# Second norms taken after the selection, chunk by chunk, with the scale on ScalarE; squares on ScalarE; router weight applied in the selected addition

### Which function is being tuned?

```
x = x + two_branch_gnn(layernorm(x), x2, adj)       # both branches multiply by adj
z = layernorm(x)
w = z @ wr + br                                     # router weight of each row
sel = the 2047 rows of largest w
x = x + where(row in sel, w * (gelu(z @ w1 + b1) @ w2 + b2), 0)
s = where(adj < 1, exp(-(1/adj - 1)**2 / 0.5), 0)   # sensitivity
x = x + s @ (layernorm(x) @ W + B)                  # the second norm is here
x = x + moe(layernorm(x))                           # 8 experts, 2 for each row
```

### What was edited?

- Nothing of the second norm is computed during the search any more. The statistics of both candidates, the addition on GpSimd, and the roots by Newton steps on VectorE or by a power on GpSimd are gone.
- After the selection VectorE goes chunk by chunk: four selected additions, four statistics, four aggregates, a wait for ScalarE, one shift. ScalarE makes the inverse root of the four variances by Ln and Exp, for which it loads a table after the FFN, and normalises the chunk.
- The FFN's output leaves PSUM in one copy for each chunk without the router weight; the weight goes into the scalar of the selected addition (`selw`).
- The square of the sensitivity is done by ScalarE, not by VectorE. The scale for chunk 7 of the first norm moves from GpSimd to ScalarE.
- Three of the four loads of w1 are issued after the FFN, in turn with those of w2. `turn(0)` stands three units later.

```diff
-            for q in range(E // EG):
-                load_parts(w1hi, w1lo, 0, q, w1_in)
+            load_parts(w1hi, w1lo, 0, 0, w1_in)
             sp.wait_ge(down_done, HB * NC)
             for u in range(WTL, NC):
                 load_weights(u)
-            for q in range(E // EG):
-                load_parts(w2hi, w2lo, 1, q, w2_in)
+            for q in range(1, E // EG):
+                load_parts(w1hi, w1lo, 0, q, w1_in)
+                load_parts(w2hi, w2lo, 1, q - 1, w2_in)
+            load_parts(w2hi, w2lo, 1, E // EG - 1, w2_in)
...
-            def with_ffn(f):
-                pool.wait_ge(u_ready, NC)
-                pool.wait_ge(y_ready, CT * (f + 1))
-                if f >= 2:
-                    pool.wait_ge(xa_used, CT * (f - 1))
-                pool.tensor_tensor(xa(f)[:, :, :], XU[:, f * CT:(f + 1) * CT, :], VM[:, f * CT:(f + 1) * CT, :], ALU.add).then_inc(xa_ready, 1)
...
-                scale(c)
+                if c < NC - 1:
+                    scale(c)
...
-            for f in range(NC):
-                if f + 2 < NC:
-                    zp_low(f + 2)
-                if f >= 2:
-                    with_ffn(f - 2)
-            def late_scale(f, end):
-                s = slice(T + f * CT, T + end * CT)
-                pool.wait_ge(late_stat, end * CT - LATE)
-                own.link(pool.tensor_scalar(rs_v[:, s], mv[:, s, 1], EPS, None, ALU.add))
-                pool.tensor_tensor(rs_y[:, s], rs_v[:, s], mhalf[:, 0:1].to_broadcast([P, (end - f) * CT]), ALU.pow).then_inc(late_rs, end - f)
-            with_ffn(NC - 2)
-            late_scale(LATE // CT, NC - 1)
-            with_ffn(NC - 1)
-            late_scale(NC - 1, NC)
+            for f in range(2, NC):
+                zp_low(f)
...
+            def square(g, s):
+                if s < len(SENS[g]):
+                    act.wait_ge(rec_done, SENS[g][s] + 1)
+                    act.activation(sens[s][:, :], sens[s][:, :], ACT.Square, bias=cb[:, 1:2]).then_inc(q_ready, 1)
             def sensitivity(g, s):
                 if s < len(SENS[g]):
                     act.wait_ge(q_ready, SENS[g][s] + 1)
-                    act.activation(sens[s][:, :], sens[s][:, :], ACT.Exp, scale=-2.0, bias=cb[:, 1:2]).then_inc(sens_ready, 1)
+                    act.activation(sens[s][:, :], sens[s][:, :], ACT.Exp, scale=-2.0).then_inc(sens_ready, 1)
...
                 act.wait_ge(yt_done, f + 1)
-                act.wait_ge(w_ready, f + 1)
-                for k in range(CT):
-                    t = f * CT + k
-                    act.activation(VM[:, t, :], bank[YTURN][:, k * D:(k + 1) * D], ACT.Copy, scale=wtok[:, t:t + 1]).then_inc(y_ready, 1)
+                a = f * CT
+                act.activation(VM[:, a:a + CT, :], bank[YTURN][:, :].rearrange("p (t d) -> p t d", t=CT), ACT.Copy).then_inc(y_ready, 1)
...
+            def scale(c):
+                act.wait_ge(stat_ready, CT * c)
+                act.activation(rs_v[:, 0:CT], mv[:, 0:CT, 1], ACT.Ln, bias=cb[:, 2:3]).then_inc(rs1_ready, 1)
+                act.wait_ge(rs1_ready, 2 * NG + 1)
+                act.activation(rs_y[:, 0:CT], rs_v[:, 0:CT], ACT.Exp, scale=-0.5).then_inc(rs_ready, 1)
...
+            scale(NC - 1)
...
                 if f:
+            act.preload_act_table_set("natural_log_exp_and_others")
+            def second_scale(c):
+                s = slice(c * CT, (c + 1) * CT)
+                act.wait_ge(late_stat, (c + 1) * CT)
+                act.activation(rs_v[:, s], mv[:, s, 1], ACT.Ln, bias=cb[:, 2:3]).then_inc(late_rs, 1)
+                act.wait_ge(late_rs, 2 * c + 1)
+                act.activation(rs_y[:, s], rs_v[:, s], ACT.Exp, scale=-0.5).then_inc(late_rs, 1)
+            for c in range(NC):
+                if c == 1:
                     ffn_evac(NC - 1)
-                if i == 2:
+                if c == 2:
                     ffn_scale(NC - 1)
-                act.wait_ge(nmr_ready, 1 + (i * CT >= LATE) + (i == NC - 1))
-                act.wait_ge(xu_ready, (i + 1) * CT)
-                act.activation(VM[:, i * CT:(i + 1) * CT, D - 1], ones[:, 0:CT], ACT.Copy).then_inc(ones_col, 1)
-                for t in range(i * CT, (i + 1) * CT):
+                second_scale(c)
+                act.wait_ge(nmr_ready, c + 1)
+                act.activation(VM[:, c * CT:(c + 1) * CT, D - 1], ones[:, 0:CT], ACT.Copy).then_inc(ones_col, 1)
+                for t in range(c * CT, (c + 1) * CT):
                     act.activation(VM[:, t, 0:D - 1], XU[:, t, 0:D - 1], ACT.Identity, bias=nmr[:, t:t + 1],
-                                   scale=rsx[:, t:t + 1]).then_inc(z2_ready, 1)
+                                   scale=rs_y[:, t:t + 1]).then_inc(z2_ready, 1)
...
-            def square(g, s):
-                if s < len(SENS[g]):
-                    dve.wait_ge(rec_done, SENS[g][s] + 1)
-                    dve.scalar_tensor_tensor(out=sens[s][:, :], in0=sens[s][:, :], scalar=2.0, in1=sens[s][:, :],
-                                             op0=ALU.subtract, op1=ALU.mult).then_inc(q_ready, 1)
...
-            def stats_before(c):
-                for k in range(CT):
-                    t = c * CT - CT + k
-                    own.do(dve.bn_stats(bnx[:, t, :], XU[:, t, :]))
-            def stats_after(f):
-                dve.wait_ge(xa_ready, f + 1)
-                for k in range(CT):
-                    dve.bn_stats(bnx[:, f * CT + k + T, :], xa(f)[:, k, :]).then_inc(xa_used, 1)
...
-                if asked[0] == 3:
-                    stats_before(NC)
-                if asked[0] in STATS_AT:
-                    stats_after(STATS_AT[asked[0]])
-                if asked[0] == 9:
-                    own.wait()
-                    dve.wait_ge(xa_used, LATE)
-                    moments(T + LATE, bnx)
-                    rsqrt_start(mv[:, 0:T + LATE, 1], T + LATE)
-                if asked[0] == 10:
-                    newton(T + LATE, 3)
-                    shift(0, T + LATE, 0, LATE)
...
+            own.link(dve.tensor_tensor(selw[:, :], sel[:, :], wtok[:, :], ALU.mult))
+            def second_norm(c):
+                s = slice(c * CT, (c + 1) * CT)
+                dve.wait_ge(y_ready, c + 1)
+                for t in range(c * CT, (c + 1) * CT):
+                    own.do(dve.scalar_tensor_tensor(out=XU[:, t, :], in0=VM[:, t, :], scalar=selw[:, t:t + 1],
+                                                    in1=XU[:, t, :], op0=ALU.mult, op1=ALU.add))
+                own.wait()
+                for t in range(c * CT, (c + 1) * CT):
+                    own.do(dve.bn_stats(bn6[:, t, :], XU[:, t, :]))
+                own.wait()
+                for t in range(c * CT, (c + 1) * CT):
+                    dve.bn_aggr(mv[:, t, :], bn6[:, t, :]).then_inc(late_stat, 1)
+                dve.wait_ge(late_rs, 2 * (c + 1))
+                dve.scalar_tensor_tensor(out=nmr[:, s], in0=mv[:, s, 0], scalar=-1.0, in1=rs_y[:, s],
+                                         op0=ALU.mult, op1=ALU.mult).then_inc(nmr_ready, 1)
+            for c in range(NC):
+                second_norm(c)
...
-            def late_norm(f, end):
-                a, b = f * CT, end * CT
-                for chunk in range(f, end):
-                    stats_after(chunk)
-                dve.wait_ge(xa_used, b)
-                for t in range(T + a, T + b):
-                    dve.bn_aggr(mv[:, t, :], bnx[:, t, :]).then_inc(late_stat, 1)
-                dve.wait_ge(late_stat, b - LATE)
-                dve.wait_ge(late_rs, end - LATE // CT)
-                shift(T + a, b - a, a, b)
-                second_norm(a, b)
-            second_norm(0, LATE)
-            for i in range(NC):
-                if i == LATE // CT:
-                    late_norm(i, NC - 1)
-                if i == NC - 1:
-                    late_norm(NC - 1, NC)
-                dve.wait_ge(y_ready, CT * (i + 1))
-                dve.wait_ge(xa_ready, i + 1)
-                select(i)
...
-            turn(0)
             for n in range(ALL1 - R1, ALL1):
+                if n == ALL1 - 1:
+                    turn(0)
```

More of the change, by code:

```diff
@@ L87, in build_program @@
     EG = 2
-    PARTS_IN_AT = {c * NU1 + p: i for c in PARTS for i, p in zip(PARTS[c], (3, 7, 12) if c < NC - 1 else (2, 5, 8, 11))}
-    PARTS_OUT_AT = {c * NU1 + p: i for c in PARTS for i, p in zip(PARTS[c], (10, 15, 20) if c < NC - 1 else (7, 10, 13, 15))}
+    PARTS_IN_AT = {c * NU1 + p: i for c in PARTS for i, p in zip(PARTS[c], (3, 7, 12) if len(PARTS[c]) < 4 else (2, 5, 8, 11))}
+    PARTS_OUT_AT = {c * NU1 + p: i for c in PARTS for i, p in zip(PARTS[c], (10, 15, 20) if len(PARTS[c]) < 4 else (7, 10, 13, 15))}
     SENS_UNITS = [(g, s) for g in range(NS) for s in range(len(SENS[g]))]
@@ L95, in build_program @@
     COUNT_FROM, COUNT_STEP = 16, 4
-    LATE = CT * (NC - 4)
     ORDER = unit_order(NC, NU1)
@@ L109, in build_program @@
     APART = 3
-    assert NS < NC - 1 and E == 8 and LATE == CT * 4
+    assert NS < NC - 1 and E == 8
```

(184 more changed lines are left out.)

6 lines of the change are left out of this document (removed).

### What did one profiled run look like?

The page is one execution under the profiler, slowest core; times in us unless marked ns, Lnnn a source line. Parts: engine busy times, 40 slices in busy tenths (PEclk is TensorE's granted clock), DMA queues, the critical chain, the costliest instruction groups (busy, mean ns, idle before and its releaser), DMA issues.

```text
span 552.4 us, 7161 instructions; the slowest of 8 cores (551.9 to 553.0 us)
## 1 busy us (share of the span) xinstructions
PE 544.6 (99%) x2470; PEld 434.9 (79%) x2470; DVE 409.1 (74%) x784; ACT 351.6 (64%) x531; POOL 165.8 (30%) x154
## 2 busy tenths in 40 slices
PE   8999999999999999999999999999999999999997
PEld 4788888888888888888888878888765665889876
DVE  5666686777687879869687786766649878636897
ACT  5777876866686766657765773464236666738763
POOL 2322376300331006011123121411203341416684
PEclk9999999999999999999999999999999999999999
DMA  8999979799599977986999989995069801950000
GB/s 236 312 302 330 310 236 300 224 293 305 164 311 270 262 227 238 287 255 192 279 286 301 299 247 259 236 266 185 1 211 284 266 1 21 265 172 1 3 0 19
DMA packets 38468, 119.53 MB, mean 216 GB/s; under 512 B 4128, under 2 KB 5408, under 8 KB 38432
## 3 DMA queue, kind: packets, MB, share of 16 engines
q1 hardware_dynamic: 38432, 119.08, 72.0%
HBM read 102.03 MB, written 17.04 MB: 216 GB/s over the span
## 4 chain that ended last, share of the span: by engine, by line
PE 84%; DVE 8%; ACT 2%; issue 2%; DMA 2%; POOL 1%; SPq 1%; DVEq 0%; ACTq 0%; POOLq 0%
PE bank L1391 24%; PE bank L1393 24%; PE bank L1392 24%; PE bank L1475 4%; PE bank L1442 3%; PE bank L1576 3%; DMA raw<-stream_dram 2%; DVE hfull L1310 1%; PE bank L1432 1%; DVE XU L1242 1%; DVE hlo L1318 1%; ACT ahi L649 1%; PE bank L1484 1%; DVE alo L930 1%; POOL hlo L611 0%
## 5 line engine op out<-in xcount | busy, mean ns | idle before, releaser
L930 DVE TENSOR_TENSOR alo<-raw,ahi 128x1024 fp32r<-128x1024 f32 x126 | 166.0, 1322 | 89.4 <-ACT ahi L649 88.8
L649 ACT ACTIVATE ahi<-raw 128x1024 fp32r<-128x1024 f32 x126 | 133.0, 1057 | 115.8 <-PE bank L1393 113.8
L1391 PE MATMUL bank<-ahi,xhi 128*128 128x512 f32 x512 | 201.8, 394 | 1.9 <-DVE alo L930 1.0
L1392 PE MATMUL bank<-alo,xhi 128*128 128x512 f32 x512 | 199.6, 390 | 0.0
L1393 PE MATMUL bank<-ahi,xlo 128*128 128x512 f32 x512 | 199.3, 389 | 0.0
L1391 PEld LDWEIGHTS bank<-ahi,xhi 128*128 128x128 f32 x512 | 96.1, 188 | 24.1 <-issue 1.7
L1392 PEld LDWEIGHTS bank<-alo,xhi 128*128 128x128 f32 x512 | 96.2, 188 | 20.3 <-issue 0.7
L1393 PEld LDWEIGHTS bank<-ahi,xlo 128*128 128x128 f32 x512 | 96.1, 188 | 20.3
L548 POOL TENSOR_TENSOR phi<-stage,cp 128x512 fp32r<-128x512 f32 x16 | 21.1, 1319 | 95.5 <-DMA stage<-moe_w_dram 95.5
L524 POOL TENSOR_SCALAR rs_v<-mv 128x4 f32<-128x4 f32 x7 | 4.2, 606 | 138.4 <-DVE mv L989 138.4
L611 POOL TENSOR_TENSOR hlo<-hfull,hhi 128x512 fp32r<-128x512 f32 (+1 forms) x24 | 31.1, 1326 | 9.7 <-ACT hhi L840 9.7
(11 more groups left out here) (246 smaller groups left out, 806.2 us busy)
## 6 DMA issues: line engine op xcount, KB each, us to landing
raw<-stream_dram SPq DMA_DIRECT2D x126, 512.0 KB, 7.0
sens<-stream_dram SPq DMA_DIRECT2D x16, 512.0 KB, 6.5
sens_dram<-sens SPq DMA_DIRECT2D x16, 512.0 KB, 8.6
wt<-sens_dram SPq DMA_DIRECT2D x8, 1024.0 KB, 9.9
stage<-moe_w_dram SPq DMA_DIRECT2D x16, 256.0 KB, 7.5
parts_dram<-phi SPq DMA_DIRECT2D x16, 256.0 KB, 7.3
parts_dram<-plo SPq DMA_DIRECT2D x16, 256.0 KB, 10.0
w1hi<-parts_dram SPq DMA_DIRECT2D x4, 512.0 KB, 21.5
```

The source lines that it names most:

```text
L649: act.activation(ahi[n % R1][:, :], raw[n % A1][:, :], ACT.Copy).then_inc(hi_ready, 1)
L930: dve.tensor_tensor(alo[n % R1][:, :], raw[n % A1][:, :], ahi[n % R1][:, :].bitcast(f32), ALU.subtract).then_inc(lo_ready, 1)
L1391: pe.matmul(dst, whi, mhi, start=start, stop=False)
L1392: pe.matmul(dst, whi, mlo, start=False, stop=False)
```

### How fast was the old version?

| | |
|---|---|
| median of three runs | 556.67 us |
| profiled execution's own time | 555.6 us |
| span of the profile, core 3 | 553.0 us |
| busy share PE, DVE, ACT, POOL | 99%, 74%, 64%, 30% |
| PE busy from 300 to 395 us (first pass) | 95.00 us |
| PE busy from 424 to 468 us (FFN, search) | 43.71 us |
| PE busy from 468 to 488 us (neighbour sum, first half) | 19.84 us |
| PE busy from 488 to 498 us (second half) | 10.00 us |
| granted TensorE clock in all these | 1.00 |

### What did the forecast say?

TensorE was taken as the bound: first tile at 469.6, seven turns of 3.4 and a last half of 1.85 end the first half at 495.3 against 488.0, +7.3 us, less at most 0.5 of relief: 563.6 us, range 560.5 to 567.5.

### What happened to the run time?

New time over old: 1.010, so slower.

The kernel with the change takes 561.58 us (median) against 556.39 us for the kernel before, run beside it: a ratio of 1.010, with a 95% interval of 1.0074 to 1.0126. It is slower by about 5.2 us. The profiled execution took 561.0 us, with a span of 559.0 us on its slowest core.

The account below looks back on a forecast made before the run.

Parts of the forecast that it names:

- TensorE bounds this stage: Neighbour sum after the router FFN: TensorE sets the pace, 3.69 us per chunk, some 1.85 us for one half.
- only the halves of later chunks expose the loop: First half of the sum: 3.7 us of TensorE work hides the loop for three chunks, 1.85 for the other five does not.
- The start slip of 1.7 us: Start of the neighbour sum: last scaling, table load at 1.28, Ln and Exp bring the first tile about 1.7 us later.
- The turn of 3.4 us: Loop of VectorE and ScalarE after the selection: one chunk's turn takes roughly 3.4 us, seven turns until the eighth chunk.
- The five groups of operations: Within one turn: selected additions 1.1 us, statistics 0.86, aggregates 0.38, Ln 0.29, Exp 0.21.
- The shift and the handovers: Within one turn: the shift and five handovers between engines, together about 0.5 us.
- the second half gives nothing back: Second half of the sum: operands all ready, it recovers nothing and the experts wait behind it, +7.3 us.
- the reordered loads come in time: Reordered loads: they come before their use; no time was given for them.
- relief in the first pass: First pass: square and statistics leaving VectorE are hidden behind TensorE, worth no more than 0.5 us.
- The rival, cheap handovers and a hidden loop: Sum and before: cheap handovers hide the loop, lighter VectorE ends TensorE stalls, about 1 us; 555.8 us, faster 0.05.
- The lower clock as a risk upwards: TensorE idles for nearly half of each turn; a lower granted clock would add some microseconds.

### Why was the prediction right in direction and range, and too high by 1.7 us in the change?

The main cause: the change puts moments, inverse root and shift of the second norm between the selection and the neighbour sum, as a loop in which VectorE and ScalarE wait for each other. TensorE then waited 5.2 us for normalised tiles, 1.73 at the start and three times 1.17 before the last three (5, 6 and 7) of the eight chunks of rows, where it had waited 0.2. The kernel went from 556.39 to 561.58 us. When VectorE did the statistics one chunk ahead, with no operation more or less, the turn (from the shift of one chunk to the shift of the next) fell from 3.13 to 2.42 us, the waits from 5.2 to 2.0 us and the time to 557.75 us, against 555.96 for the kernel before beside it.

- **That TensorE bounds this stage and only the halves of later chunks expose the loop: right.** It goes through chunks 0 to 4 without a wait other than the first, and waits before 5 to 7, where it has 1.97 us of work in a turn of 3.13.
- **The start slip of 1.7 us: right in size, in part by luck.** TensorE's first gap is 1.73 us, and from the transposes of the FFN's last but one chunk to the sum it took 1.66 us longer than before. The prediction named table load, Ln and Exp, 1.78 us together. ScalarE's way from the copy to its first write of normalised chunk 0 grew by 2.2 us, as the shift and the handovers come on top; and its copy, now one operation, took 0.60 us instead of 1.14, which the prediction did not count. The two nearly cancel. The table load took 1.28 us and Ln began 0.01 us after it. The Trainium skill, in ScalarE: Activation LUTs, section What ACT_TABLE_LOAD costs, gives 1283 ns for the load and about 1380 ns more for a drain, 2.66 us for a switch. The trace agrees with the load and shows no drain after it: ScalarE's copy ended at 467.28, the load began at 467.30, and Ln at 468.59. Here the measurement decides, and the switch cost 1.3 us.
- **The turn of 3.4 us: this is the term that was mis-sized.** It measured 3.13 us. The five groups of operations were forecast at 2.84 us and took 2.89. The shift and the handovers, forecast at about 0.5 and rounded up by 0.06 to give 3.4, took 0.24. Seven turns make 1.9 us of the difference, of which some 0.4 us in the FFN and a slightly longer last half chunk (1.97 us for 1.85) took back a part. So the first half was read 6.0 us later than before, not 7.3. The forecast of 563.6 us was 2.0 us above the measured time, and its change of 6.9 us was 1.7 above the 5.2 measured. Within these, 0.4 us of relief that was subtracted did not come, and the time grew by 0.8 us less than the mean span.
- **That the second half gives nothing back, and that the reordered loads come in time: right.** The second half took 9.30 us before and after, and the experts behind it 55.7 us in both.
- **That relief in the first pass is worth at most 0.5 us: right.** The residual addition comes at 412.79 before and 412.89 after, and with the square alone on ScalarE the ratio was 1.0005 (0.9995 to 1.0015), with mean spans 0.4 us longer and not shorter.
- **The rival, cheap handovers and a hidden loop: refuted.** Handovers were cheaper than forecast, but the operations of a turn, done one after the other, take 2.89 us by themselves, and TensorE eats half a chunk in 1.97. Nor were stalls before the sum ended; there was one more.
- **The lower clock as a risk upwards: it did not come.** The granted clock of the profiled execution was 1.00 in the stretch with the gaps.
- **Not foreseen: some 0.4 us in the FFN.** From the selection keys, with which the search begins, to the sum it took 2.09 us more, of which 1.66 are the start slip. The rest is for the most part TensorE waiting 0.37 us for the second count of the search; the section on the hardware shows why.

What stays open: with the statistics one chunk ahead and chunk 0's inverse root on GpSimd too, the kernel still took 1.0033 times the time before (1.0021 to 1.0045). Of the 1.6 us by which its mean span is longer, 0.93 lie in the first half of the sum, where VectorE's turn of 2.4 us is still longer than TensorE's 1.97, 0.2 between the keys and the sum, 0.17 before the residual addition and 0.33 behind the sum. For the last no cause was found. The 0.17 may be the square on ScalarE, which alone made the mean spans 0.4 us longer; no run took it out of the changed kernel.

### What carries over to other kernels?

Count a loop between two engines as one turn: the sum of the operations of both and their handovers, against what the bounding engine eats in one turn; busy shares don't show it, and here both engines were busy about two thirds of the span while the kernel slowed. If such a loop can't be avoided, let the producer work one item ahead before it waits, which took no added operation here and brought back some two thirds of the loss. The statistics of both candidates were nearly free in the shadow of a stage bound by TensorE, though they were computed twice; computing them once, but later, was not.

### What did the runs show of the hardware that was not expected?

An operation of VectorE can be held for as long as one of GpSimd runs. The timelines after and before, at the second step of the search:

```profile
426.47 1.27 POOL L525 TENSOR_TENSOR zp<-zT,zp 128x512 fp32r<-128x512 f32 x1 [6.66 <-ACT zp L660]
426.52 1.25 DVE L1064 TENSOR_SCALAR thr<-steps,Thi 128x15 f32<-128x15 f32 x1
...
429.21 0.18 PE L1434 MATMUL bank<-cnt,ones 128*128 128x15 bf16 x1 [0.37 <-DVE cnt L1060]
```

```profile
426.38 0.23 DVE L1192 TENSOR_SCALAR thr<-steps,Thi 128x15 f32<-128x15 f32 x1
...
426.65 0.66 DVE L1193 TENSOR_TENSOR ms<-khi,thr 128x480 f32<-128x480 f32 x1
426.86 1.60 POOL L531 TENSOR_TENSOR zp<-zT,zp 128x512 fp32r<-128x512 f32 x1 [7.19 <-ACT zp L684]
427.35 0.66 DVE L1156 TENSOR_REDUCE cnt<-ms 128x15 bf16<-128x480 f32 x1
...
428.54 0.18 PE L1524 MATMUL bank<-cnt,ones 128*128 128x15 bf16 x1
```

The same operation on 15 elements took 0.23 us before, when it began ahead of GpSimd's, and 1.25 us after, when it began 0.05 us behind it; both then ended within 0.03 us of each other. In these rows the one that comes second pays: before, GpSimd's began 0.21 us into a comparison of VectorE, which kept its 0.66 us, and took 1.60 us instead of 1.27. In the changed kernel TensorE waited 0.37 us for the count that hung on it. On cores 0, 3 and 6 of the changed kernel the same operation of the same pair takes 1.24 us. The Trainium skill says in Advanced Engine Details and Errata, section VectorE Performance Modes, that the second SBUF port of VectorE is shared with GpSimd, so that GpSimd's instructions and VectorE's in its two-port modes interfere or block each other. The trace fits this, with 1.0 us lost, but does not show in which mode VectorE's operation ran. No run moved GpSimd's operation alone, so the link to the 0.4 us is read from the traces and not tried.
